# A decoder layer on eight cores: the list of units laid anew, and a buffer zeroed by ScalarE

## The chip, the cores and the metric

One Trainium2 chip; the program runs on 8 of its cores at once, each on 4 of the 32 batch entries. The metric is the device time of the slowest core, in microseconds (us). The kernel before was timed in three runs, and its profile is one further execution.

## What is computed

One decoder layer on x [32, 100, 256], with a context [32, 1444, 64] for the cross attention. Each of the three parts adds its result to x:

```python
x = x + attn(layernorm(x))            # 32 query heads, 8 key heads of 64; rope; causal; a sink per head
x = x + xattn(layernorm(x), ctx_512)  # 16 heads of 16; causal, so rows 0 to 99 of the context count
x = x + ffn(layernorm(x))             # 704 wide
...
xr = (x / scale)[:, idx]; qx = fp8(xr / scale_x)      # activations: reordered, rounded to fp8
Wr = W[:, idx];           qw = fp8(Wr / w_scale)      # weights too, with a scale a row
y  = qx * scale_x @ (qw * w_scale).T * scale          # gate, up and down
t  = silu(g) * u
```

All products are float32 in the reference.

## The kernel before, in words

**Work and groups.** A core takes its 4 batch entries as two groups of two (group 0 and group 1). Float32 products are made of three f16 ones: each operand is split into a high half (f16) and a low one (the rest), and hi x hi, lo x hi and hi x lo are added in PSUM (`product`, L519). ScalarE makes the high halves, VectorE or GpSimd the low ones.

**One list sets the order on every engine.** `ORDER` (lines 62 to 126) has 327 entries `(group, unit)`. Each engine, SyncE (SP) for the transfers among them, walks through it with its own `part` function and does its share of each unit; it waits only on semaphores of its data and buffers:

```python
def run(eng, part):
    for at in ORDER:
        g, unit = at
        part(at, g, g % 2, unit)
```

So an engine can't pass a unit whose share waits. PSUM has three wide slots (two banks) and two narrow ones, handed out in turn in the order of the list.

**The units that the change and the prediction speak of.**
- `wload n`: SP loads a piece of a weight, 256 KB, to one of 12 stages, which lie in the space of the queries (`QA`) and of the cross keys (`XK`) that are needed later. A stage is used again when an earlier piece has been split. `wsplit n`: ScalarE makes the high half (L773), VectorE the low half (L1119).
- `load`, `ln 1`, `nrm 1`, `xT 1`: the rows of x; VectorE's statistics (L1151 to L1158), GpSimd's reciprocal root (L987), VectorE's normalised rows (L1166), TensorE's turned rows (L661), halved by ScalarE (L843) and VectorE (L1097). In `nrm 1` GpSimd also adds the output bias to x (L993).
- `onehot`, `count d`, `count u`: reorder indices as 0/1 rows (VectorE), counted by TensorE, taken from PSUM by VectorE (L1140) and ScalarE (L778). In `count u` GpSimd also starts the two first indirect gathers of feed-forward weight rows (L920).
- `qk n` (ten a group): a block of four heads of queries or keys. TensorE makes it, ScalarE adds the bias (L851, two passes), VectorE makes the rope products with cosine and sine (L1209, L1210), GpSimd their two sums (L1000, L1001). `split n`: ScalarE makes the high half of the sums (L859), VectorE or GpSimd the low half (L365, GpSimd's for group 1 and for `split 0`), SP writes the block to a scratch in DRAM. `kload` and `qload j` bring it back, heads laid out for the scores. `v b`: values, taken from PSUM by VectorE (L1217).
- `M a b j`: scores of eight heads for the row maxima (TensorE L543, VectorE's maximum L1225). `mT a b`: the maxima turned (L687), then stored as mask rows (SP L479). `S a b j`: the scores again, turned, with the maxima in them (TensorE L563 to L567), exponentials by ScalarE (L872). `V a b j` (L590, L1255 to L1263), `OT` (turned outputs, L601), `Y` (output projection, L519). With `c` instead of `a` the same for the cross attention.
- `mask rows n`, `scale rows n`, `round rows n`, `turn rows n`: the feed-forward weights, eight blocks of rows: GpSimd masks them (and gathers the next), VectorE finds their scales (L1064 to L1070), ScalarE takes absolute values (L788), VectorE rounds (L1075, L1079), GpSimd finishes them (L970, L975), TensorE turns them.
- `xk`, `xkload`: the cross keys, and SP's eight transfers (L499) that lay them out in `XK`, of which all the rest must be zero. `xzero` makes it zero: GpSimd's `memset` of 128x3200 float32 (L938), after the last weight split, since weight stages lie there. SP (L490) and TensorE (L541) wait for it through the semaphore `xqk_zero`. `xv`, `xq`: values and queries of the cross attention.
- `ln 2`, `ln 3`, `y`, `qT`, `G`, `U`, `h`, `hk`, `tq`, `tT`, `D`: norms and the feed-forward part; they fill the end.

Of the kernel before, what the change touches and what calls it, by code (L numbers as in the profile page):

```python
# [1412 lines left out]
```

## Time and profile before

| | us |
|---|---|
| median of the 3 runs | 251.82 |
| the runs | 250.92, 251.82, 269.2 |
| the profiled execution | 251.15 |
| its span on the slowest core (core 5) | 248.8 |
| spans of the eight cores | 247.2 to 248.8 |

The span reaches from the first to the last instruction; 2.35 us of the profiled execution's time lie outside it. Times in the rows below count from the span's start, on core 5. PE is TensorE's matmul, PEld its weight load, DVE VectorE, ACT ScalarE, POOL GpSimd, SP SyncE. In a timeline's row stand the start, the duration, the engine, the line, the operation, the output and its inputs by the program's names, the shape, and in brackets the idle time of that engine just before and what ended it.

### The profile page before, as it was taken

What the parts mean: (1) busy time and instruction counts of PE and PEld (TensorE: products, weight loads), DVE (VectorE), ACT (ScalarE), POOL (GpSimd) and SP (SyncE); (2) the same over time, 40 slices, a digit from 0 to 9 for tenths busy, and PEclk for the clock granted to TensorE, in tenths of its full rate; (3) what the DMA queues carried; (4) which work ended last, traced back from release to release, by engine and by line L of the source; (5) the groups of instructions that cost most, each with busy time, mean ns of one, the idle gap of its engine ahead of it and who ended that gap; (6) DMA issues with size and microseconds to landing.
All of it is one profiled execution on the core that took longest, in us unless ns stands there. A gap on an engine that the chain in (4) does not pass through costs nothing.

```text
span 248.4 us, 4746 instructions; the slowest of 8 cores (247.2 to 248.8 us)
## 1 busy us (share of the span) xinstructions
PE 179.4 (72%) x1692; PEld 152.1 (61%) x1692; DVE 192.0 (77%) x437; ACT 104.0 (42%) x236; POOL 121.4 (49%) x125
## 2 busy tenths in 40 slices
PE   0065745647367999899987999999999897760703
PEld 0052624636356889698866879999988776740401
DVE  0396897798989698989989788662699798989581
ACT  3114564435246497846133555371342234442211
POOL 3146567793987987879860062514130334403000
PEclk9999599799889999999999999999999999995555
DMA  5965855545764157783401021000100000000000
GB/s 103 236 231 150 273 164 148 145 124 129 166 181 109 57 129 197 214 178 98 91 9 35 4 61 40 26 1 3 25 11 1 5 0 6 16 0 16 0 16 16
DMA packets 24416, 21.20 MB, mean 85 GB/s; under 512 B 16370, under 2 KB 20314, under 8 KB 24394
## 3 DMA queue, kind: packets, MB, share of 16 engines
q1 hardware_dynamic: 23850, 19.47, 29.6%
q0 software_dynamic: 544, 1.44, 2.4%
q8 instruction: 13, 0.21, 0.4%
q14 instruction: 9, 0.07, 0.1%
HBM read 15.88 MB, written 4.51 MB: 82 GB/s over the span
## 4 chain that ended last, share of the span: by engine, by line
DVE 47%; PE 24%; issue 13%; POOL 7%; ACT 5%; DMA 2%; SPq 1%; DVEq 0%; ACTq 0%; POOLq 0%
PE slot L590 7%; PE slot L519 3%; DVE rope L1210 3%; DVE row_max_a L1225 3%; POOL rope_sums L1000 3%; DVE rope L1209 2%; DVE attn_out L1263 2%; PE slot L571 2%; PE slot L563 2%; DVE attn_outT_lo L1097 2%; DVE wo_lo L1119 2%; DVE row_max_c L1225 2%; DVE ffn_rows L1079 2%; PE slot L743 2%; DMA maskT_m<-neg_max_a 2%
## 5 line engine op out<-in xcount | busy, mean ns | idle before, releaser
L519 PE MATMUL slot<-xT_hi,wqk_hi 128*128 128x200 f16 x80 | 22.5, 282 | 19.8 <-DVE wqk_lo L1119 7.9
L1000 POOL TENSOR_TENSOR rope_sums<-rope 128x200 f32<-128x200 f32 x20 | 21.6, 1078 | 13.8 <-DVE rope L1210 13.2
L970 POOL TENSOR_TENSOR ffn_rows<-ffn_rows 128x512 f32<-128x512 f32 (+2 forms) x8 | 11.6, 1450 | 34.1 <-DVE ffn_rows L1079 34.1
L590 PE MATMUL slot<-V,probs 100*100 100x68 f32 x256 | 25.0, 251 | 0.0
L590 PEld LDWEIGHTS slot<-V,probs 100*100 100x100 f32 x256 | 24.1, 168 | 0.9 <-issue 0.3
L519 PEld LDWEIGHTS slot<-xT_hi,wqk_hi 128*128 128x128 f16 x80 | 8.7, 109 | 22.7 <-issue 12.5
L519 PE MATMUL slot<-xT_lo,wqk_hi 128*128 128x200 f16 x80 | 22.5, 282 | 0.0
L519 PE MATMUL slot<-xT_hi,wqk_lo 128*128 128x200 f16 x80 | 22.5, 281 | 0.0
L987 POOL TENSOR_TENSOR rstd<-var_eps,half 100x1 f32<-100x1 f32 (+1 forms) x10 | 6.4, 636 | 25.7 <-DVE var_eps L1158 25.7
L872 ACT ACTIVATE probs<-slot 100x800 f32<-100x800 f32 x16 | 13.3, 834 | 11.5 <-PE slot L567 11.5
L543 PE MATMUL slot<-maskM,idb 100*100 100x400 bf16 x48 | 16.9, 352 | 1.4 <-issue 0.5
L519 PE MATMUL slot<-wo_hi,attn_outT_hi 128*100 128x256 f16 x64 | 17.5, 273 | 0.5 <-DVE wo_lo L1119 0.5
L859 ACT ACTIVATE split<-rope_sums 128x400 f16<-128x400 f32 x20 | 10.6, 532 | 17.0 <-POOL rope_sums L1001 13.5
L851 ACT ACTIVATE rope<-slot,bqk 128x200 f32<-128x200 f32 x40 | 14.7, 421 | 6.9 <-PE slot L519 6.7
L519 PE MATMUL slot<-wo_hi,attn_outT_lo 128*100 128x256 f16 x64 | 17.4, 273 | 0.0
L519 PE MATMUL slot<-wo_lo,attn_outT_hi 128*100 128x256 f16 x64 | 17.4, 272 | 0.0
L1225 DVE TENSOR_REDUCE row_max_a<-slot 100x8 f32<-100x800 f32 x16 | 16.2, 1026 | 0.5 <-PE slot L547 0.4
L661 PE MATMUL slot<-id,XN 100*128 100x100 f32 x16 | 3.0, 296 | 16.7 <-DVE XN L1166 15.3
L1210 DVE TENSOR_TENSOR rope<-rope,sinT 128x400 f32<-128x400 f32 x20 | 14.8, 740 | 0.0
L590 PE MATMUL slot<-XV,xprobs 100*100 100x68 f32 x128 | 12.6, 252 | 1.9 <-issue 1.9
L975 POOL TENSOR_TENSOR qT_tT<-ffn_rows,ffn 128x512 f16<-128x512 f32 (+2 forms) x8 | 13.7, 1709 | 0.6
L590 PEld LDWEIGHTS slot<-XV,xprobs 100*100 100x100 f32 x128 | 12.0, 168 | 2.4 <-issue 2.1
(205 smaller groups left out, 588.6 us busy)
## 6 DMA issues: line engine op xcount, KB each, us to landing
rotated_qk<-split SPq DMA_DIRECT2D x20, 200.0 KB, 2.0
QA<-rotated_qk SPq DMA_DIRECT2D x32, 100.0 KB, 3.0
XK<-in_woT SPq DMA_DIRECT2D x8, 256.0 KB, 3.7
QA<-in_wqkT SPq DMA_DIRECT2D x6, 256.0 KB, 8.7
maskT_m<-in_maskT SPq DMA_DIRECT2D x2, 625.0 KB
XK<-in_wqkT SPq DMA_DIRECT2D x4, 256.0 KB, 4.4
KA<-rotated_qk SPq DMA_DIRECT2D x8, 100.0 KB, 2.6
ffn_rows<-in_w_down SPq DMA_DIRECT2D x2, 352.0 KB, 3.3
```

The source lines that it names most:

```text
L519: ins = pe.matmul(out, a(x), b(y), start=(first and i == 0), stop=(last and i == len(pairs) - 1))
L543: pe.matmul(tile(at, *t)[0:T, k, 0:4 * T], idb[0:T, :], maskM[:], start=True, stop=False)
L590: ins = pe.matmul(tile(at, *t)[0:T, n // 4, (n % 4) * W:(n % 4) * W + W], PR[kind][:, p, n * T:(n + 1) * T], v, start=True, stop=True)
L851: ins = act.activation(ab[:, n % 2, h, :], tile(at, *unit)[:, 0, h * N:(h + 1) * N], ACT.Identity, bias=bqk[:, 2 * u + h:2 * u + h + 1])
L859: act.activation(R[n % 2][:, 0:2, :], rsum[:, n % 2, :, :], ACT.Copy).then_inc(rope_hi, 1)
L872: act.activation(PR[kind][:, j % 2 if kind == "a" else 0, :].rearrange("p (k n) -> p k n", k=2), tile(at, *unit)[0:T, :, 0:4 * T], ACT.Exp ...
L970: pool.tensor_tensor(w, w, wf[2][0:rows, 0:m * cols], ALU.subtract).then_inc(row_sub, 1)
L975: pool.tensor_tensor(wq[0:rows, 0:m * cols].rearrange("p (m n) -> p m n", m=m), w.rearrange("p (m n) -> p m n", m=m), cnt.unsqueeze(1).bro ...
L987: pool.tensor_tensor(rstd[n][:, c], ve[n][:, c], half[:, c], ALU.pow).then_inc(ln_rstd[n], 1)
L1000: pool.tensor_tensor(rsum[:, k, 0, :], abcos[:, k, 0, :], ab[:, k, 1, :], ALU.subtract)
L1210: dve.tensor_tensor(ab[:, k], ab[:, k], sinT[:].unsqueeze(1).broadcast_to([P, 2, N]), ALU.mult).then_inc(rope_rot, 1)
L1225: dve.tensor_reduce(mx[kind][b][:, 8 * j:8 * j + 8], ps[0:T, :, 0:4 * T].rearrange("p k (h n) -> p k h n", n=T), AX.X, ALU.max).then_inc(f ...
```

## The change

1. The list of units is laid anew. It has the same 327 entries. The order of the early part and of the middle differs in many places; from `xq 0` of group 1 on in few (`tq 1` ahead of `D 0` of group 0, `qT 1` of group 1 ahead of its `tT 0`, group 0's `D 1` and some norms moved by a few places).
2. `xzero` is ScalarE's now: two `activation` operations that copy a constant table times 0.0, each over half of the buffer. The waits for it count to 2.
3. ScalarE begins with a `Copy` of one number to a tile of its own.

```diff
 ORDER = (
-    (0, ('wload', 1)), (0, ('load',)), (0, ('zero',)), (0, ('ln', 1)), (0, ('wsplit', 1)), (0, ('nrm', 1)),
-    (0, ('wload', 0)), (1, ('load',)), (0, ('wload', 11)), (0, ('wsplit', 0)), (1, ('ln', 1)), (0, ('xT', 1)),
-    (0, ('wload', 5)), (0, ('wload', 2)), (0, ('onehot',)), (0, ('wload', 3)), (0, ('wload', 10)), (0, ('qk', 0)),
-    (0, ('wload', 4)), (0, ('wsplit', 3)), (0, ('qk', 1)), (0, ('later',)), (0, ('wsplit', 10)), (0, ('split', 0)),
-    (0, ('wsplit', 2)), (0, ('count', 'd')), (0, ('wload', 6)), (1, ('nrm', 1)), (0, ('count', 'u')),
-    (0, ('wload', 16)), (0, ('wload', 8)), (0, ('wsplit', 11)), (0, ('qk', 2)), (0, ('split', 1)), (0, ('qk', 3)),
-    (0, ('wload', 7)), (0, ('wload', 9)), (0, ('wsplit', 4)), (0, ('wsplit', 5)), (0, ('wsplit', 6)), (0, ('v', 0)),
-    (0, ('split', 2)), (0, ('qk', 4)), (0, ('split', 3)), (0, ('kload',)), (0, ('wsplit', 7)), (0, ('qk', 5)),
-    (0, ('wsplit', 9)), (0, ('split', 4)), (0, ('qk', 6)), (0, ('v', 1)), (0, ('split', 5)), (0, ('wsplit', 8)),
-    (0, ('qk', 7)), (0, ('wsplit', 16)), (0, ('mask rows', 0)), (0, ('qload', 0)), (0, ('split', 6)),
-    (0, ('split', 7)), (0, ('qk', 8)), (0, ('qk', 9)), (1, ('xT', 1)), (0, ('scale rows', 0)), (0, ('M', 'a', 1, 0)),
-    (0, ('qload', 1)), (0, ('cload',)), (0, ('split', 8)), (1, ('qk', 0)), (0, ('split', 9)), (0, ('qload', 2)),
-    (0, ('round rows', 0)), (0, ('wload', 13)), (0, ('qload', 3)), (1, ('qk', 1)), (0, ('wload', 14)),
-    (0, ('M', 'a', 0, 0)), (1, ('v', 0)), (0, ('wload', 12)), (0, ('mask rows', 1)), (1, ('split', 0)),
-    (1, ('qk', 2)), (0, ('M', 'a', 0, 1)), (0, ('wload', 17)), (1, ('split', 1)), (0, ('wsplit', 13)), (1, ('qk', 3)),
...
-    (1, ('qload', 3)), (0, ('xzero',)), (0, ('scale rows', 4)), (1, ('M', 'a', 0, 0)), (0, ('round rows', 4)),
-    (1, ('M', 'a', 0, 1)), (0, ('xk',)), (0, ('nrm', 2, 0)), (0, ('xkload',)), (1, ('M', 'a', 0, 2)),
...
+    (0, ('wload', 1)), (0, ('load',)), (0, ('zero',)), (0, ('wload', 0)), (0, ('wsplit', 1)), (0, ('wload', 11)),
+    (0, ('wload', 2)), (0, ('wload', 3)), (0, ('ln', 1)), (0, ('nrm', 1)), (1, ('load',)), (0, ('wload', 6)),
+    (0, ('wload', 4)), (0, ('wsplit', 0)), (0, ('xT', 1)), (0, ('wload', 5)), (0, ('onehot',)), (0, ('wsplit', 3)),
+    (0, ('wload', 10)), (0, ('qk', 0)), (0, ('later',)), (0, ('wsplit', 2)), (0, ('wsplit', 11)), (0, ('qk', 1)),
+    (0, ('wsplit', 4)), (0, ('split', 0)), (0, ('count', 'd')), (0, ('wload', 9)), (0, ('qk', 2)), (0, ('wsplit', 5)),
+    (0, ('split', 1)), (0, ('wload', 8)), (0, ('qk', 3)), (1, ('ln', 1)), (0, ('wsplit', 6)), (0, ('count', 'u')),
+    (0, ('wload', 7)), (0, ('split', 2)), (0, ('wsplit', 10)), (1, ('nrm', 1)), (0, ('cload',)), (0, ('qk', 4)),
+    (0, ('split', 3)), (0, ('wsplit', 7)), (0, ('kload',)), (0, ('qk', 5)), (0, ('wsplit', 8)), (0, ('split', 4)),
+    (0, ('qk', 6)), (0, ('split', 5)), (0, ('qk', 7)), (0, ('v', 0)), (0, ('wsplit', 9)), (0, ('qload', 0)),
+    (0, ('split', 6)), (0, ('qk', 8)), (0, ('split', 7)), (0, ('qload', 1)), (0, ('wload', 16)),
+    (0, ('mask rows', 0)), (0, ('v', 1)), (0, ('qk', 9)), (1, ('xT', 1)), (0, ('split', 8)), (0, ('scale rows', 0)),
+    (1, ('v', 0)), (0, ('round rows', 0)), (0, ('split', 9)), (0, ('M', 'a', 0, 0)), (1, ('qk', 0)),
+    (0, ('M', 'a', 0, 1)), (1, ('qk', 1)), (0, ('qload', 2)), (0, ('qload', 3)), (0, ('wload', 13)),
+    (0, ('mask rows', 1)), (0, ('ctxT',)), (0, ('wload', 17)), (0, ('wload', 12)), (0, ('wsplit', 16)),
...
+    (0, ('scale rows', 1)), (0, ('mT', 'a', 0, 0)), (0, ('wload', 15)), (0, ('round rows', 1)), (0, ('M', 'a', 1, 2)),
+    (0, ('wsplit', 13)), (1, ('split', 2)), (1, ('split', 3)), (0, ('M', 'a', 1, 3)), (0, ('wload', 22)),
...
+    (1, ('M', 'a', 1, 0)), (0, ('OT', 'a', 1, 3)), (0, ('xk',)), (1, ('qload', 3)), (0, ('mask rows', 4)),
+    (0, ('xzero',)), (0, ('scale rows', 4)), (1, ('M', 'a', 0, 1)), (1, ('M', 'a', 1, 1)), (0, ('xkload',)),
+    (0, ('ln', 2, 0)), (0, ('round rows', 4)), (0, ('nrm', 2, 0)), (0, ('Y', 'a', 1, 0)), (0, ('ln', 2, 1)),
...
 )
...
-                        sp.wait_ge(xqk_zero, 1)
+                        sp.wait_ge(xqk_zero, 2)
...
-                        pe.wait_ge(xqk_zero, 1)
+                        pe.wait_ge(xqk_zero, 2)
...
+            act.wait_ge(fills, 1)
+            act.activation(first_act[:], half[0:1, 0:1], ACT.Copy)
...
+                elif what == "xzero":
+                    act.wait_ge(const_ld, 16 * len(consts))
+                    act.wait_ge(lo_done, len(splits))
+                    for k in range(2):
+                        x = XKs[:].bitcast(F32)[:, k * XH * N // 2:(k + 1) * XH * N // 2]
+                        act.activation(x.rearrange("p (k n) -> p k n", n=N), cosT[:].unsqueeze(1).broadcast_to([P, XH // 2, N]), ACT.Copy,
+                                       scale=0.0).then_inc(xqk_zero, 1)
...
-                elif what == "xzero":
-                    pool.wait_ge(lo_done, len(splits))
-                    pool.memset(XKs[:].bitcast(F32), 0.0).then_inc(xqk_zero, 1)
```

## Rows read from the trace of the kernel before

**Rows 1.** Windows, core 5: window, length, busy PE, PEld, DVE, ACT, POOL; clock, DMA, GB/s.

```profile
17.00:80.00 63.00, 43.60 (x317) 34.81 (x318) 54.06 (x96) 29.32 (x73) 44.65 (x45) 0.81 0.58 153
80.00:182.00 102.00, 97.37 (x982) 86.17 (x981) 81.88 (x200) 51.78 (x121) 55.12 (x50) 1.00 0.29 74
120.00:135.00 15.00, 12.08 (x116) 10.18 (x116) 13.48 (x31) 3.57 (x12) 8.57 (x7) 1.00 0.23 53
182.00:223.00 41.00, 34.30 (x361) 29.52 (x358) 36.30 (x89) 14.64 (x30) 12.80 (x12) 1.00 0.02 5
```

**Rows 2.** Timeline of VectorE, 26 to 70 us: the rows after idle time over 1 us.

```profile
26.15 1.45 DVE L1119 SCALAR_TENSOR_TENSOR wqk_lo<-QA,wqk_hi 128x512 f16<-128x512 f32 x1 [2.15 <-ACT wqk_hi L773]
...
30.55 0.69 DVE L1119 SCALAR_TENSOR_TENSOR wv_lo<-XK,wv_hi 128x512 f16<-128x512 f32 x1 [1.04 <-ACT wv_hi L773]
...
49.99 0.95 DVE L365 TENSOR_TENSOR split<-rope_sums,split 128x400 f16<-128x400 f32 x1 [1.64 <-ACT split L859]
...
58.61 0.58 DVE L365 TENSOR_TENSOR split<-rope_sums,split 128x400 f16<-128x400 f32 x1 [1.09 <-ACT split L859]
...
69.92 0.69 DVE L1119 SCALAR_TENSOR_TENSOR wo_lo<-XK,wo_hi 128x512 f16<-128x512 f32 x1 [1.84 <-ACT wo_hi L773]
```

**Rows 3.** Timeline of all engines, 45 to 49.4 us.

```profile
45.02 0.68 DVE L1217 SCALAR_TENSOR_TENSOR V<-slot,bv_bc 100x512 f32<-100x512 f32 x1
...
45.17 3.65 POOL L1000 TENSOR_TENSOR rope_sums<-rope 128x200 f32<-128x200 f32 x1 [1.00 <-DVE rope L1210]
...
48.78 0.60 POOL L1001 TENSOR_TENSOR rope_sums<-rope 128x200 f32<-128x200 f32 x1
```

**Rows 4.** Timeline of TensorE: `S a 0 0` of group 0, `xq 0` of group 1.

```profile
80.36 0.33 PE L563 MATMUL slot<-maskT_m,idb 103*100 103x400 bf16 x1
...
181.68 0.22 PE L519 MATMUL slot<-xT_hi,wxq_hi 128*128 128x100 f16 x1
```

**Rows 5.** Timeline of all engines, 15.2 to 16.6 us.

```profile
15.27 0.74 DVE L1151 BATCH_NORM_STATS2 stats<-X 100x6 f32<-100x256 f32 x2
15.79 0.50 ACT L843 ACTIVATE xT_hi<-slot 128x400 f16<-128x400 f32 x1 [3.00 <-PE slot L661]
...
16.44 0.17 DVE L1158 TENSOR_SCALAR var_eps<-mv 100x2 f32<-100x2 f32 x1
16.52 0.57 DVE L1097 TENSOR_TENSOR xT_lo<-slot,xT_hi 128x400 f16<-128x400 f32 x1
```

**Rows 6.** Timeline of GpSimd, 29 to 34 us.

```profile
29.25 1.27 POOL L993 TENSOR_TENSOR X<-X,bo_bc 100x512 f32<-100x512 f32 x1 [2.20 <-DVE XN L1166]
30.70 1.60 POOL L920 DMA_INDIRECT ffn_rows<-in_w_gate,idx_d  x1 [0.17 <-issue]
32.57 0.96 POOL L920 DMA_INDIRECT ffn_rows<-in_w_up,idx_d  x1 [0.27 <-issue]
```

**Rows 7.** Timeline of all engines, 121 to 125.3 us: the zeroing and `scale rows 4`.

```profile
121.37 2.76 POOL L938 MEMSET XK<- 128x3200 f32 x1
...
122.45 1.72 DVE L1070 TENSOR_SCALAR wr<-wr 128x2 f32<-128x2 f32 x1
...
124.22 0.91 ACT L788 ACTIVATE ffn_rows<-ffn_rows,wr 128x256 f32<-128x256 f32 x2 [5.07 <-DVE wr L1070]
...
125.16 0.43 DVE L1075 TENSOR_SCALAR ffn_rows<-ffn_rows 128x512 f32<-128x512 f32 x1 [0.99 <-ACT ffn_rows L788]
```

**Rows 8.** Lines by form, core 5: busy us, mean ns of one, idle before.

```profile
L788 ACT ACTIVATE ffn_rows<-ffn_rows,wr 128x704 f32<-128x704 f32 x2 | 1.8, 875 | 0.0
```

**Rows 9.** Timeline of SP's queue, 120 to 140 us.

```profile
127.97 5.12 SPq L499 DMA_DIRECT2D XK<-xsplit  x8
```

**Rows 10.** Timeline of TensorE, 128 to 133 us.

```profile
128.26 0.39 PE L661 MATMUL slot<-id,XN 100*128 100x100 f32 x2 [0.98 <-DVE XN L1166]
...
132.34 0.26 PE L687 MATMUL slot<-id,row_max_a 100*32 100x100 f32 x1 [0.83 <-DVE V L1217]
```

**Rows 11.** Timeline of ScalarE, its first row.

```profile
0.74 1.28 ACT L773 ACT_TABLE_LOAD   x1 [0.74 <-PEq L1403]
```

More of the change, by code:

```diff
@@ L73 @@
-    (0, ('split', 7)), (0, ('qk', 8)), (0, ('qk', 9)), (1, ('xT', 1)), (0, ('scale rows', 0)), (0, ('M', 'a', 1, 0)),
-    (0, ('qload', 1)), (0, ('cload',)), (0, ('split', 8)), (1, ('qk', 0)), (0, ('split', 9)), (0, ('qload', 2)),
-    (0, ('round rows', 0)), (0, ('wload', 13)), (0, ('qload', 3)), (1, ('qk', 1)), (0, ('wload', 14)),
-    (0, ('M', 'a', 0, 0)), (1, ('v', 0)), (0, ('wload', 12)), (0, ('mask rows', 1)), (1, ('split', 0)),
[7 rows of a table removed]
-    (0, ('wsplit', 12)), (1, ('qk', 6)), (0, ('wload', 18)), (0, ('wload', 21)), (1, ('split', 5)),
[3 rows of a table removed]
@@ L88 @@
-    (0, ('wload', 20)), (1, ('split', 6)), (0, ('wsplit', 17)), (0, ('wsplit', 19)), (0, ('V', 'a', 1, 1)),
-    (0, ('wsplit', 18)), (1, ('split', 7)), (0, ('mask rows', 3)), (0, ('S', 'a', 1, 2)), (0, ('turn rows', 2)),
[3 rows of a table removed]
-    (1, ('split', 9)), (0, ('turn rows', 3)), (0, ('mask rows', 4)), (1, ('M', 'a', 1, 0)), (0, ('wsplit', 21)),
-    (0, ('ln', 2, 0)), (0, ('xv', 0)), (0, ('OT', 'a', 1, 2)), (1, ('M', 'a', 1, 1)), (0, ('OT', 'a', 1, 3)),
-    (1, ('qload', 3)), (0, ('xzero',)), (0, ('scale rows', 4)), (1, ('M', 'a', 0, 0)), (0, ('round rows', 4)),
[30 rows of a table removed]
+    (0, ('wload', 1)), (0, ('load',)), (0, ('zero',)), (0, ('wload', 0)), (0, ('wsplit', 1)), (0, ('wload', 11)),
@@ new lines @@
+    (1, ('v', 0)), (0, ('round rows', 0)), (0, ('split', 9)), (0, ('M', 'a', 0, 0)), (1, ('qk', 0)),
+    (0, ('M', 'a', 0, 1)), (1, ('qk', 1)), (0, ('qload', 2)), (0, ('qload', 3)), (0, ('wload', 13)),
+    (0, ('mask rows', 1)), (0, ('ctxT',)), (0, ('wload', 17)), (0, ('wload', 12)), (0, ('wsplit', 16)),
+    (1, ('cload',)), (1, ('split', 0)), (0, ('M', 'a', 1, 0)), (0, ('turn rows', 0)), (0, ('M', 'a', 1, 1)),
+    (1, ('split', 1)), (1, ('qk', 2)), (1, ('qk', 3)), (0, ('M', 'a', 0, 2)), (0, ('M', 'a', 0, 3)),
@@ new lines @@
+    (0, ('scale rows', 1)), (0, ('mT', 'a', 0, 0)), (0, ('wload', 15)), (0, ('round rows', 1)), (0, ('M', 'a', 1, 2)),
+    (0, ('wsplit', 13)), (1, ('split', 2)), (1, ('split', 3)), (0, ('M', 'a', 1, 3)), (0, ('wload', 22)),
+    (1, ('qk', 4)), (1, ('qk', 5)), (0, ('S', 'a', 0, 0)), (0, ('wload', 19)), (0, ('S', 'a', 0, 1)),
+    (0, ('mT', 'a', 1, 0)), (0, ('V', 'a', 0, 0)), (0, ('wsplit', 12)), (0, ('S', 'a', 0, 2)), (0, ('V', 'a', 0, 1)),
+    (0, ('wsplit', 15)), (1, ('split', 4)), (0, ('wload', 14)), (0, ('OT', 'a', 0, 0)), (0, ('wsplit', 17)),
@@ new lines @@
+    (0, ('V', 'a', 0, 2)), (0, ('OT', 'a', 0, 1)), (1, ('split', 5)), (0, ('mask rows', 2)), (0, ('S', 'a', 0, 3)),
+    (0, ('wsplit', 19)), (1, ('qk', 6)), (0, ('S', 'a', 1, 0)), (0, ('turn rows', 1)), (0, ('scale rows', 2)),
+    (0, ('V', 'a', 0, 3)), (0, ('S', 'a', 1, 1)), (0, ('round rows', 2)), (0, ('OT', 'a', 0, 2)), (1, ('qload', 0)),
+    (0, ('wload', 18)), (1, ('qload', 1)), (0, ('OT', 'a', 0, 3)), (0, ('V', 'a', 1, 0)), (0, ('S', 'a', 1, 2)),
+    (0, ('wsplit', 22)), (0, ('wsplit', 14)), (0, ('wload', 20)), (0, ('mask rows', 3)), (0, ('wload', 21)),
@@ L126 @@
+    (1, ('qk', 7)), (0, ('wsplit', 18)), (0, ('V', 'a', 1, 1)), (1, ('split', 6)), (0, ('turn rows', 2)),
+    (0, ('S', 'a', 1, 3)), (1, ('split', 7)), (0, ('scale rows', 3)), (0, ('round rows', 3)), (0, ('wsplit', 21)),
[35 rows of a table added]
 )
@@ L276, in build @@
         wr = sb("wr", [P, 2, 4], F32)
+        first_act = sb("first_act", [1, 1], F32)
         wsb = FS[:, 4 * F:4 * F + 2 * P].rearrange("p (m n) -> p m n", m=2)
```

73 rows, old and new, of the table ORDER are left out of this document.

## The prediction

> **What bounds the kernel now.** I began with the windows view of the slowest core, cut where the bound changes [rows 1]. From 17 to 80 us VectorE is busy 54.06 of 63 us and TensorE 43.60, at a granted clock of 0.81: VectorE sets the pace there, and its idle time is what a new order can take away. From 80 to 182 us TensorE is busy 97.37 of 102 us at full clock: only its 4.63 us of gaps can go. Of these 2.92 lie in 120 to 135 us, where VectorE is busy 13.48 of 15 us. From 182 us on the work hangs on a chain: neither engine is full (34.30 and 36.30 of 41 us).
>
> Next I read VectorE's timeline in the first stretch for the idle time in brackets [rows 2]: 2.15, 1.04, 1.64, 1.09 and 1.84 us, together 7.76 of the 8.94 us that it idles in 17 to 80. Every one of the five names ScalarE: VectorE's next item subtracts a half that ScalarE makes. So the question is what ScalarE waited for, and for the 1.64 us GpSimd's timeline tells it [rows 3]. One of its two sums for a rotary block, 128x200, took 3.65 us there from 45.17, the next one 0.60. The long one ran while VectorE worked without a pause, on group 0's values from 45.02 and on what followed. The sum's end released ScalarE's half, and VectorE stood still for it.
>
> The Trainium skill (SBUF — State Buffer, section "Who interferes with whom") says that a VectorE operation with two SBUF inputs and a GpSimd operation that reads SBUF want the same read interface, and that the one issued first keeps it for the whole instruction. The 3.65 against 0.60 us agree with it. By that rule a sum is starved wherever VectorE's queue of such operations has no break, whatever the list says; that is rival B.
>
> **The change part by part.** The sum is made against the profiled execution's own 251.15 us (span 248.8 and 2.35 around it); the median of the three runs is 251.82, 0.67 more.
>
> *Early part of the list.* The same units are there, so no engine's work ahead of the first `S a 0 0` (80.36 us [rows 4]) changes except by one group-1 unit noted below; only waits do.
> - The 2.15 and 1.04 us [rows 2] come from ScalarE standing behind the first `split` and the two `count` copies before it may halve weights. In the new list weight splits 2 and 11 come ahead of that, so their halves are ready. But `split 0` and `count d` now stand before `qk 2` on ScalarE, and VectorE's next products need `qk 2`. Ends: all 3.19 us go, or all stay. I take 2.5 as staying (the 2.15, since the same pass waits for the same sums, and some 0.35 for the copy), so −0.7.
> - The 1.64 us [rows 2]: `v 0`, `wsplit 9` stand now right before `split 6`, and `v 0` reads its product from PSUM, so the sums get a break. Ends 0 and −1.64; I take −1.1, as the starved sum of [rows 3] shows that one such operation (there was one at 45.02) doesn't always give it.
> - The 1.09 us goes with ScalarE's half of `split 8` ahead of `scale rows 0`, whose ScalarE part waits for VectorE: −1.1 (ends 0, −1.09).
> - The 1.84 us is the wait for a stage that was loaded late: `wsplit 13` needs `wload 13`, which SP issues only behind query loads. In the new list `wsplit 16`, whose load stands eighteen units ahead of it, has that place and `wsplit 13` comes after `M a 1 2`: −1.8 (ends 0, −1.84).
> - `ln 1` of group 1 moves from before the first `xT` to after `qk 3`. It stood from 15.27 to 16.61 us in a time when VectorE had nothing else [rows 5], as its next operation needs TensorE's turned rows; this cover goes, and its 1.33 us fall among work that bounds. The turned rows' own subtraction could begin at best at 16.29 instead of 16.52 (ScalarE's half runs 15.79 to 16.29). So +1.33 − 0.23 = +1.1; ends 0 and +1.33.
> - `count u` and group 1's `nrm 1` move behind `qk 3`, and with them GpSimd's two gathers and its bias add, 1.60, 0.96 and 1.27 us, in before one block from 29.25 to 33.53, 4.28 long with its gaps [rows 6]. Now they stand between sums of `qk 3` and `qk 4`, and the queue behind them is all sums. ScalarE's half of `split 3` and then VectorE wait for these. Ends: 0 if the gathers slip in while VectorE works off weight splits 6 and 10, and 4.28 if nothing covers them. I take +0.6, near the lower end, since VectorE has splits 6, 7 and 10 (0.69 each, as at 30.55 [rows 2]) and the products between.
>
> Early: −0.7 −1.1 −1.1 −1.8 +1.1 +0.6 = −3.0, with ends −7.76 (every named wait gone, no new one) and +1.33 + 4.28 = +5.6 (every wait stays and both new costs fall due).
>
> *The zeroed buffer.* The memset takes GpSimd 2.76 us from 121.37, and VectorE's scalings of 2 numbers a row, which started at 122.45, end with it at 124.17 [rows 7]: 1.72 us for an operation on 128x2. ScalarE's pass on the weight rows starts only then, and VectorE idles 0.99 us until 125.16. With GpSimd free I take 1.5 us of the hold as gone (1.72 less 0.17, what one on 100x2 takes at 16.44 [rows 5]), and 1.0 of idle, as two reductions for row maxima now stand behind `scale rows 4`. ScalarE's two operations write 1600 columns each. No row has that width; two passes of 256 columns take 0.91 us [rows 7], 455 ns each, and one of 704 takes 875 ns [rows 8], so a column costs 420 / 448 = 0.94 ns and 1600 of them 875 + 896 × 0.94 = 1720 ns, 3.4 us for both, by estimate. ScalarE's 5.07 us without work before its pass at 124.22 [rows 7] hide them; with that cover gone they cost up to 3.4 us (they stand in front of `scale rows 4`'s pass). The memset waited for the same last weight split, so the wait is none that is new. `xk` moves ahead of `scale rows 4` and `xkload` ahead of `nrm 2 0`; its eight issues take SP 5.12 us from 127.97 [rows 9], and behind them on SP now stand the mask rows of group 1's `mT`, and nothing needs these before `S a 0 0` of group 1. A wait of SP for the two zeroings there would hold those; it is covered while the zeroings are done by then.
>
> TensorE's largest gaps there, 0.98 and 0.83 us [rows 10], hang on VectorE's late rows. With these sooner by 2.5 us they close, so in this stretch TensorE can gain at most its 2.92 us. Mid: −2.5; ends 0 and −4.63 (every gap from 80 to 182).
>
> *The rest.* From `xq 0` of group 1 (181.68 us [rows 4]) the list differs by a few places only, and what stands there is a chain: 0 (ends −0.5 and +0.5). The ScalarE `Copy` on one number at the start: ScalarE's table load stands at 0.74 us already [rows 11], before any weight is there: 0.
>
> Sum: 251.15 − 3.0 − 2.5 = 245.65, that is 245.7 us. Faster by over 2% (about what a measurement of this kernel can tell) begins at 246.8, slower at 256.9.
>
> **The rivals.**
> - B, the order moves the starved sums but doesn't end them. For it: the 3.65 us stood with a PSUM operation close by [rows 3]. Against: the idle times of [rows 2] have four causes, not one. The 3.19 and 1.64 us stay; of −1.09 and −1.84 the moved `ln 1` takes back 1.1 and the gathers 0.6, and the rest (1.2) goes to a sum that is starved at another place, at up to 3.05 us (3.65 − 0.60); early 0; TensorE then meets the same late rows and gains 0.5: 250.6.
> - C, slower: GpSimd's block of gathers and bias add has no cover. Its place is between the sums of `qk 3` and `qk 4`, its price 4.28 us [rows 6], and it decides when the gathers start with no weight split left for VectorE ahead of `split 3`. Early −1.09 − 1.84 + 1.1 + 4.28 = +2.5, mid −0.5: 253.2.
> - D, all of the named idle time of VectorE and all gaps of TensorE go: −7.76 + 1.1 − 4.63 = −11.3, so 239.8. Against: `split 0` still stands ahead on ScalarE.
> - That the zeroing on ScalarE does nothing for VectorE belongs to B: the 0.5 is then all.
>
> **How the numbers follow.** The forecast 0.50, B 0.23, C 0.12, D 0.15. The forecast's own range is 243 to 248.5, and some 0.65 of it lies below 246.8, which gives 0.32; with D 0.47 faster. Within 2%: 0.18 + 0.23 and half of C, 0.47. Slower by over 2% is the other half of C, with an uncovered zeroing beside it (253.2 + 3.4 = 256.6 and somewhat above): 0.06. The range leaves out half of D below and a part of C above: 240.5 to 253.5.
>
> **What would show it.** TensorE's first matmul of `S a 0 0` would stand near 77.4 us instead of 80.36, and `xq 0` of group 1 near 176. VectorE's idle before `split 6`, `split 8` and a weight split in 60 to 75 us would be under 0.6 us each. No VectorE row on 128x2 would last over 0.5 us in `scale rows 4`, and TensorE would have under 1 us of gaps in the stretch that answers to 120 to 135. From `xq 0` of group 1 to the end it would take 67.1 us, as before (248.8 − 181.68). Wrong: a gap of over 2 us on VectorE near `split 3` (C), sums over 2 us at `split 5` or `split 6` (B), or ScalarE's zeroing late enough to hold `scale rows 4` or the cross keys' loads.

## The result, and the profile after

The changed kernel takes 259.79 us (median of 4 runs, 257.89 to 260.34) against 254.07 for the kernel before timed beside it. Two of the four runs of the kernel before (256.33 and 269.2 us) fell in a slower state of the chip, and such runs are left out of every ratio here. Against the other two (250.92 and 251.82) the ratio is 1.032, with a 95% interval of 1.022 to 1.042. The changed kernel is slower by 3%, where 2.4% faster was forecast. Its profiled execution took 257.89 us, 6.74 more than that of before. Durations below are of core 5 in both (span 255.7; the slowest core has 255.9).

The windows view, cut at the marks that the prediction named (columns as in [rows 1]):

```profile
17.00:79.00 62.00, 39.78 (x312) 30.40 (x310) 51.13 (x95) 28.79 (x74) 47.37 (x44) 0.81 0.56 150
79.00:186.10 107.10, 99.70 (x969) 88.30 (x970) 86.44 (x201) 54.16 (x120) 55.35 (x51) 0.97 0.29 72
85.00:95.00 10.00, 7.67 (x57) 6.23 (x56) 8.46 (x20) 6.66 (x14) 6.50 (x7) 0.83 0.47 127
112.00:122.00 10.00, 7.38 (x63) 6.81 (x63) 8.05 (x15) 2.67 (x7) 5.19 (x6) 0.83 0.50 95
```

The part between the first `S a 0 0` and group 1's `xq 0` (from here on "the middle") is 107.1 us long; before it was 101.3 on this core (181.68 − 80.36 [rows 4]). TensorE is idle 7.4 us of it, and its clock is no longer full throughout: 0.97 on average, 0.83 around 90 and around 117 us. TensorE's timeline names the places:

```profile
78.96 0.34 PE L564 MATMUL slot<-maskT_m,idb 103*100 103x400 bf16 x1 [1.24 <-DMA maskT_m<-neg_max_a]
...
87.52 0.54 PE L602 MATMUL slot<-id,attn_out 100*128 100x100 f32 x4 [2.33 <-DVE attn_out L1272]
...
116.48 0.56 PE L602 MATMUL slot<-id,attn_out 100*128 100x100 f32 x4 [2.35 <-DVE X L1282]
...
186.10 0.21 PE L520 MATMUL slot<-xT_hi,wxq_hi 128*128 128x100 f16 x1
```

The reader is to see two gaps of over 2 us, ahead of `OT a 0 0` and of `OT a 1 1`, each ended by VectorE. Before, this core had none over 1 us from 80 to 182 us ([rows 10] are the largest; the other cores had none over 1.03). Over all eight cores the middle's median is 101.7 us before and 107.3 after (first matmul to first matmul in each trace), `S a 0 0` starts at 78.9 in both, and from `xq 0` to the end of the span it is 67.1 before and 67.5 after. So all but 0.4 us of the loss lies in the middle.

What VectorE did before the second gap, in the timeline of all engines:

```profile
111.84 1.66 POOL L979 TENSOR_TENSOR ffn_rows<-ffn_rows 128x512 f32<-128x512 f32 x1 [2.43 <-DVE ffn_rows L1088]
112.28 1.65 DVE L1218 TENSOR_TENSOR rope<-rope,cosT 128x400 f32<-128x400 f32 x1
113.58 1.48 POOL L984 TENSOR_TENSOR qT_tT<-ffn_rows,ffn 128x512 f16<-128x512 f32 x1
113.85 1.63 DVE L1219 TENSOR_TENSOR rope<-rope,sinT 128x400 f32<-128x400 f32 x1
115.41 0.68 DVE L1128 SCALAR_TENSOR_TENSOR wxq_lo<-XK,wxq_hi 128x512 f16<-128x512 f32 x1
...
116.02 0.41 DVE L1282 SCALAR_TENSOR_TENSOR X<-slot,X 100x256 f32<-100x256 f32 x1
```

GpSimd rounds weight block 3 (L979, L984). The new list puts `qk 8` of group 1 and weight splits 21 and 20 right behind it, ahead of the residual that empties the slot of `Y a 0 0`. Each rope product (0.57 us elsewhere in this trace) ends 0.4 us after the rounding that it stands beside: 1.65 and 1.63 us. The residual comes at 116.02, and `OT a 1 1`, which takes that slot, 0.05 us after its end. The clock, at full until then, falls after the gap: granted 0.59 to 0.72 in 116 to 122 us on all eight cores, with 1.00 from 80 to 182 us on all eight before. TensorE's clock has two levels, 2.4 and 1.2 GHz; a mean between 1.00 and 0.50 is a mixture of them.

The Trainium skill (SBUF — State Buffer, section "Who interferes with whom") says that not the operation's shape but the order of issue decides which of VectorE and GpSimd is blocked. Here the trace agrees: GpSimd came first (111.84 against 112.28) and took 1.66 us, VectorE's product nearly trebled.

Ahead of the first gap stand four rope products, the first of them from 79.34 us, and behind them VectorE's five operations for `mT a 1 0`, which the new list puts ahead of `V a 0 0` (its timeline):

```profile
80.00 1.64 DVE L1219 TENSOR_TENSOR rope<-rope,sinT 128x400 f32<-128x400 f32 x1
...
84.03 0.24 DVE L1242 TENSOR_SCALAR neg_max_a<-slot 32x100 bf16<-32x100 f32 x1
...
86.68 0.69 DVE L1272 TENSOR_TENSOR attn_out<-slot,rden_a 100x512 f32<-100x512 f32 x1
```

Three of the products take 1.64, 1.31 and 1.31 us beside GpSimd's rounding and halves; the outputs that `OT a 0 0` waits for come last. In the kernel before they came at 84.64, ahead of `mT a 1 0`.

The zeroed buffer did what it should (timeline of all engines; compare [rows 7]):

```profile
125.04 2.97 ACT L791 ACTIVATE XK<-cosT 128x1600 f32<-128x1600 f32 x2
...
127.28 0.16 DVE L1079 TENSOR_SCALAR wr<-wr 128x2 f32<-128x2 f32 x1
...
127.89 0.90 ACT L801 ACTIVATE ffn_rows<-ffn_rows,wr 128x256 f32<-128x256 f32 x2
...
130.00 0.43 DVE L1084 TENSOR_SCALAR ffn_rows<-ffn_rows 128x512 f32<-128x512 f32 x1
```

The two operations take 2.97 us (3.4 were estimated), the scaling of 128x2 is down from 1.72 to 0.16, and VectorE has no idle time ahead of the rounding.

Early, VectorE's idle times have moved more than gone (its timeline; compare [rows 2]):

```profile
26.06 0.58 DVE L1218 TENSOR_TENSOR rope<-rope,cosT 128x400 f32<-128x400 f32 x1 [2.20 <-ACT rope L864]
...
33.16 0.58 DVE L366 TENSOR_TENSOR split<-rope_sums,split 128x400 f16<-128x400 f32 x1 [0.95 <-ACT split L872]
...
41.47 0.95 DVE L366 TENSOR_TENSOR split<-rope_sums,split 128x400 f16<-128x400 f32 x1 [2.85 <-ACT split L872]
...
49.96 0.95 DVE L366 TENSOR_TENSOR split<-rope_sums,split 128x400 f16<-128x400 f32 x1 [1.63 <-ACT split L872]
...
68.21 0.58 DVE L1218 TENSOR_TENSOR rope<-rope,cosT 128x400 f32<-128x400 f32 x1 [1.22 <-ACT rope L864]
```

### The profile page after: what moved, and what is told of

It is laid out like the page before. It is cut to its first block, busy times and chain, and to the rows that moved or that the text cites. A ratio compares the mean times of both kernels' runs of the same rounds, so it can differ in the third digit from the quotient of the medians.

```text
span 255.9 us, 4746 instructions; the slowest of 8 cores (253.2 to 255.9 us)
## 1 busy us (share of the span) xinstructions
PE 189.0 (74%) x1692; PEld 159.7 (62%) x1692; DVE 196.8 (77%) x437; ACT 107.9 (42%) x239; POOL 122.5 (48%) x124
## 4 chain that ended last, share of the span: by engine, by line
DVE 38%; PE 33%; issue 12%; POOL 10%; ACT 4%; SPq 1%; DMA 1%; DVEq 0%; POOLq 0%; ACTq 0%
PE slot L520 8%; PE slot L591 7%; DVE rope L1219 3%; POOL rope_sums L1009 3%; DVE rope L1218 3%; PE slot L744 3%; DVE row_max_a L1234 2%; PE slot L564 2%; PE slot L602 2%; DVE row_max_c L1234 2%; PE slot L572 2%; DVE ffn L1116 1%; POOL rope_sums L1010 1%; DVE ffn_rows L1142 1%; PE slot L567 1%
## 5 line engine op out<-in xcount | busy, mean ns | idle before, releaser
L520 PE MATMUL slot<-xT_hi,wqk_hi 128*128 128x200 f16 x80 | 24.9, 311 | 11.6 <-ACT rope L864 7.0
L979 POOL TENSOR_TENSOR ffn_rows<-ffn_rows 128x512 f32<-128x512 f32 (+2 forms) x8 | 13.0, 1622 | 31.2 <-DVE ffn_rows L1088 31.2
L1009 POOL TENSOR_TENSOR rope_sums<-rope 128x200 f32<-128x200 f32 x20 | 19.6, 982 | 15.7 <-DVE rope L1219 15.7
L520 PE MATMUL slot<-xT_lo,wqk_hi 128*128 128x200 f16 x80 | 24.9, 312 | 0.0
L520 PE MATMUL slot<-xT_hi,wqk_lo 128*128 128x200 f16 x80 | 24.7, 309 | 0.0
L1218 DVE TENSOR_TENSOR rope<-rope,cosT 128x400 f32<-128x400 f32 x20 | 15.6, 778 | 6.3 <-ACT rope L864 6.3
L520 PEld LDWEIGHTS slot<-xT_hi,wqk_hi 128*128 128x128 f16 x80 | 9.8, 123 | 14.5 <-ACT rope L864 7.4
L544 PE MATMUL slot<-maskM,idb 100*100 100x400 bf16 x48 | 17.9, 372 | 0.5 <-issue 0.5
L1219 DVE TENSOR_TENSOR rope<-rope,sinT 128x400 f32<-128x400 f32 x20 | 17.6, 882 | 0.0
L1010 POOL TENSOR_TENSOR rope_sums<-rope 128x200 f32<-128x200 f32 x20 | 14.6, 732 | 0.0
L548 PEld LDWEIGHTS slot<-KA,QA 128*100 128x100 f16 x128 | 12.4, 147 | 2.4 <-issue 0.2
```

The lines of the kernel that those rows point to most:

```text
L520: ins = pe.matmul(out, a(x), b(y), start=(first and i == 0), stop=(last and i == len(pairs) - 1))
L544: pe.matmul(tile(at, *t)[0:T, k, 0:4 * T], idb[0:T, :], maskM[:], start=True, stop=False)
L548: ins = pe.matmul(tile(at, *t)[0:T, k, h * T:(h + 1) * T], QA[:, head, columns(b)], KA[:, head // 4, columns(b)], start=False, stop=(h == 3))
L979: pool.tensor_tensor(w, w, wf[2][0:rows, 0:m * cols], ALU.subtract).then_inc(row_sub, 1)
L1009: pool.tensor_tensor(rsum[:, k, 0, :], abcos[:, k, 0, :], ab[:, k, 1, :], ALU.subtract)
L1010: pool.tensor_tensor(rsum[:, k, 1, :], abcos[:, k, 1, :], ab[:, k, 0, :], ALU.add).then_inc(rope_sum, 1)
```

## The experiments

All twelve have the zeroing on ScalarE and the `Copy`; only lists differ where nothing else is said. The table gives the start of `S a 0 0` and the length of the middle (medians over eight cores of each trace; core 0 for e10_splits_ahead, whose median is 105.2) and the ratio to the kernel before with its interval. The interval of e10_splits_ahead rests on two runs and that of e14_norm_behind on three.

| run | S a 0 0, us | middle, us | ratio |
|---|---|---|---|
| before | 78.9 | 101.7 | |
| changed kernel | 78.9 | 107.3 | 1.032 (1.022 to 1.042) |
| e1_zero_alone | 78.6 | 100.1 | no interval; two runs, 249.61 and 249.85 us |
| e2_early_new | 78.8 | 100.8 | 0.997 (0.994 to 1.001) |
| e3_late_new | 78.9 | 106.1 | 1.025 (1.018 to 1.032) |
| e4_qk8_ahead | 78.1 | 109.2 | 1.032 (1.023 to 1.041) |
| e6_both_moves | 77.8 | 107.8 | 1.026 (1.019 to 1.033) |
| e7_two_spots | 78.0 | 105.0 | 1.017 (1.011 to 1.023) |
| e8_short_rounding | 78.1 | 104.4 | 1.012 (1.004 to 1.020) |
| e10_splits_ahead | 79.2 | 105.0 | 1.017 (1.009 to 1.025) |
| e11_spots_again | 79.2 | 104.0 | 1.012 (1.008 to 1.015) |
| e12_bias_late | 76.9 | 101.0 | 0.998 (0.994 to 1.001) |
| e13_two_terms | 80.8 | 101.0 | 1.002 (1.000 to 1.004) |
| e14_norm_behind | 77.0 | 101.0 | 0.994 (0.991 to 0.997) |

**Which part of the change.** e1_zero_alone has the list of before. e2_early_new has the new order up to the first `S a 0 0` and the old one from there (below), e3_late_new the reverse:

```diff
 ORDER = (
-    (0, ('wload', 1)), (0, ('load',)), (0, ('zero',)), (0, ('ln', 1)), (0, ('wsplit', 1)), (0, ('nrm', 1)),
...
+    (0, ('wload', 1)), (0, ('load',)), (0, ('zero',)), (0, ('wload', 0)), (0, ('wsplit', 1)), (0, ('wload', 11)),
...
     (0, ('S', 'a', 0, 0)), (0, ('S', 'a', 0, 1)), (0, ('V', 'a', 0, 0)), (0, ('S', 'a', 0, 2)),
...
```

> The list of before, with the zeroing on ScalarE and the first Copy. Theory M (the time is lost in the middle of the new list: VectorE is held by GpSimd at two places, TensorE runs dry for over 2 us there, and its clock falls to half): no stretch at half clock between the first S a 0 0 and S c 1 0, time 249 to 252 us, that is 0 to 2.5 us below before. Theory Z (the zeroing on ScalarE costs: 3 us in front of scale rows 4, SP and TensorE waiting for two signals): 253 us or more, and idle time on VectorE ahead of round rows 4.

> The new list up to the first S a 0 0, the old list from there on. Theory M: from S a 0 0 to group 1's xq 0 101 to 102 us as in before, no half clock there; S a 0 0 near 79 us; time within 2 us of before (249 to 253). Theory E (the early part of the new list costs, in what it leaves behind for the middle): 256 us or more, with the middle at 105 us or more.

> The old list up to the first S a 0 0, the new list from there on, zeroing on ScalarE. Theory M (the new list loses its time between S a 0 0 and group 1's xq 0): that part takes 106 to 109 us on most cores against 100.1 with the old list and the same zeroing, with TensorE gaps over 2 us near 86 and 113 us and a half clock behind each; time 256 to 260. Theory P (only the new early part together with the new late one loses time, as each half alone fits): middle 102 or less, time within 2 us of before.

The zeroing alone shortens the middle by 1.2 to 1.6 us on every core: it gains, theory Z falls. The new early part alone is level with before: theory E falls. The new late part behind the old early one costs 6.0 us of the middle against the 100.1 of e1_zero_alone: the loss lies in the order of the middle. The gap ahead of `OT a 1 1` is there again (2.36 us, at 113.8 on core 5). The one ahead of `OT a 0 0` isn't; in its place there is one of 1.85 us at 91, which the transfer of the mask rows for `S a 1 0` ended. VectorE's timeline of e3_late_new tells why:

```profile
78.96 0.57 DVE L1219 TENSOR_TENSOR rope<-rope,sinT 128x400 f32<-128x400 f32 x1
...
81.05 0.25 DVE L1242 TENSOR_SCALAR neg_max_a<-slot 32x100 bf16<-32x100 f32 x1 [0.55 <-PE slot L688]
...
83.74 0.69 DVE L1272 TENSOR_TENSOR attn_out<-slot,rden_a 100x512 f32<-100x512 f32 x1
```

The four products take 0.57 us each there, GpSimd's rounding beside them is held instead (3.44 us), and VectorE is ready for `mT a 1 0` before TensorE is. So the new place of `mT a 1 0` alone makes no gap; the held products ahead of it have a share in the first one.

**The place of one unit.** e4_qk8_ahead has the first move, e6_both_moves both:

```diff
-    (1, ('split', 7)), (0, ('scale rows', 3)), (0, ('round rows', 3)), (0, ('wsplit', 21)), (1, ('qk', 8)),
+    (1, ('split', 7)), (1, ('qk', 8)), (0, ('scale rows', 3)), (0, ('round rows', 3)), (0, ('wsplit', 21)),
...
-    (0, ('S', 'a', 0, 1)), (0, ('mT', 'a', 1, 0)), (0, ('V', 'a', 0, 0)), (0, ('wsplit', 12)), (0, ('S', 'a', 0, 2)),
+    (0, ('S', 'a', 0, 1)), (0, ('V', 'a', 0, 0)), (0, ('wsplit', 12)), (0, ('S', 'a', 0, 2)), (0, ('mT', 'a', 1, 0)),
```

> The changed kernel with one unit moved: qk 8 of group 1 ahead of scale rows 3 instead of behind round rows 3. Theory M: its two products on VectorE take 0.6 to 1.0 us each instead of 1.65 and 1.63, TensorE's gap of 2.4 us ahead of OT a 1 1 and the half clock near 117 us go, and the time falls by 2 to 4 us against the changed kernel (254 to 257). Theories Z and E: within 1 us of the changed kernel.

> The changed kernel with two units moved: qk 8 as in the run beside it, and mT a 1 0 of group 0 back behind S a 0 2, so that VectorE does V a 0 0 first. Theory M: the gap of 1.3 to 2.3 us ahead of OT a 0 0 and the half clock near 90 us go too; time 251 to 254 us, about before; the middle 102 to 103 us. Theories Z and E: 257 us or more.

In e4_qk8_ahead the products shrank as expected (1.00 and 0.56 us), but the gap stayed. The timeline of all engines, core 5:

```profile
114.30 1.64 POOL L979 TENSOR_TENSOR ffn_rows<-ffn_rows 128x512 f32<-128x512 f32 x1 [2.49 <-DVE ffn_rows L1088]
114.75 1.75 DVE L1128 SCALAR_TENSOR_TENSOR wxq_lo<-XK,wxq_hi 128x512 f16<-128x512 f32 x1
116.03 1.60 POOL L984 TENSOR_TENSOR qT_tT<-ffn_rows,ffn 128x512 f16<-128x512 f32 x1
116.42 0.41 DVE L1282 SCALAR_TENSOR_TENSOR X<-slot,X 100x256 f32<-100x256 f32 x1
...
116.88 0.93 PE L602 MATMUL slot<-id,attn_out 100*128 100x100 f32 x4 [2.85 <-DVE X L1282]
```

The low half of weight split 20 took the place of the products: 1.75 us instead of 0.68, and TensorE waits 2.85. So theory M named the wrong culprit: it isn't that one unit; another operation with two SBUF inputs that stands there is held as well. Being held makes 1.07 us of this gap. The rest is VectorE's own work ahead of the residual: it is still scaling the rows of block 3 (until 114.22) when TensorE runs dry (114.03). The middle grew to 109.2 with the half clock: five of the eight cores spend 10 to 17 us of it at half, where seven spend 6.8 us in the changed kernel. The three cores of e4_qk8_ahead that spend 6.8 us have middles of 106.8 to 107.2.

In e6_both_moves the rope products ahead of `V a 0 0` are still held (1.64, 1.31 and 1.31 us on core 5), yet the gap ahead of `OT a 0 0` is gone (it starts at 84.54): that gap took both, the held products and `mT a 1 0` ahead of `V a 0 0`. But one of 1.53 us opens ahead of `OT a 0 1`, the half clock near 90 us stays, and the gap ahead of `OT a 1 1` is 2.85 us as in e4_qk8_ahead. Its time was missed too: 257.8 us, where 251 to 254 was expected.

**The mechanism, from both sides.** e8_short_rounding keeps the list and takes GpSimd's rounding away; e10_splits_ahead puts two weight splits behind the rounding in the old list.

```diff
+                    if n == 3:                                            # e8_short_rounding
+                        pool.tensor_tensor(w[:, 0:2], w[:, 0:2], wf[2][0:rows, 0:2], ALU.subtract).then_inc(row_sub, 1)
...
+                        pool.tensor_tensor(wq[0:rows, 0:2], w[:, 0:2], cnt[:, 0:2], ALU.mult).then_inc(row_q, 1)
...
-    (0, ('wsplit', 22)), (1, ('kload',)), (0, ('Y', 'a', 0, 0)),                  # e10_splits_ahead
+    (0, ('wsplit', 22)), (0, ('wsplit', 21)), (0, ('wsplit', 20)), (1, ('kload',)), (0, ('Y', 'a', 0, 0)),
```

> The changed kernel with its list untouched; GpSimd's two rounding operations of weight block 3 take 2 columns instead of 512, so the rounding of that block is left out. Theory M2: the two products of qk 8 take 0.56 to 0.7 us each (1.65 and 1.63 in the changed kernel), VectorE's eviction of Y a 0 0 comes 2 us sooner, TensorE's gap ahead of OT a 1 1 falls under 1 us, the half clock near 117 us goes; time 2.5 to 4.5 us under the changed kernel. If the products are late for another reason: they stay over 1 us and the gap stays.

> The old list with the zeroing on ScalarE, and weight splits 21 and 20 moved from behind V a 1 3 to between split 22 and Y a 0 0 of group 0, that is behind the rounding of block 3. Theory M2: the two low halves are held by GpSimd's rounding (1.2 to 1.75 us each instead of 0.7 to 0.8), the residual of Y a 0 0 is 2 to 2.8 us late, TensorE runs dry for over 2 us ahead of OT a 1 1, the clock falls to half near 115 to 120 us, middle 103 to 104.5 us against 100.1. If VectorE has slack there: middle 100 to 101.

e8_short_rounding, timeline of all engines:

```profile
110.65 0.57 POOL L980 TENSOR_TENSOR ffn_rows<-ffn_rows 128x2 f32<-128x2 f32 x1 [2.42 <-DVE ffn_rows L1094]
111.09 0.57 DVE L1224 TENSOR_TENSOR rope<-rope,cosT 128x400 f32<-128x400 f32 x1
...
111.57 0.57 DVE L1225 TENSOR_TENSOR rope<-rope,sinT 128x400 f32<-128x400 f32 x1
...
112.66 0.42 DVE L1288 SCALAR_TENSOR_TENSOR X<-slot,X 100x256 f32<-100x256 f32 x1
...
113.14 0.56 PE L602 MATMUL slot<-id,attn_out 100*128 100x100 f32 x4 [0.21 <-DVE X L1288]
```

The products are at 0.57, the gap is 0.21 us, and the clock stays at 1.00 in 112 to 122 us; the middle is 2.9 us shorter, with the other spot (a gap of 2.32 us ahead of `OT a 0 0`) untouched. e10_splits_ahead, timeline of core 0:

```profile
111.79 1.26 DVE L1128 SCALAR_TENSOR_TENSOR wxo_lo<-XK,wxo_hi 128x512 f16<-128x512 f32 x1
112.58 1.59 POOL L984 TENSOR_TENSOR qT_tT<-ffn_rows,ffn 128x512 f16<-128x512 f32 x1
112.97 1.74 DVE L1128 SCALAR_TENSOR_TENSOR wxq_lo<-XK,wxq_hi 128x512 f16<-128x512 f32 x1
...
115.10 0.83 PE L602 MATMUL slot<-id,attn_out 100*128 100x100 f32 x4 [2.99 <-DVE X L1282]
```

Two units moved in the old list make the same gap (2.99 us), a granted clock of 0.74 in 112 to 125 us and a middle of 105.0 instead of 100.1, somewhat more than expected. Of the 3.0 us that the two low halves take there, 1.6 us is being held (0.68 each without it). Both runs bear out M2 for the second gap: e8_short_rounding takes 2.14 us off it, the time by which its two products shrank. Its time fell by more than expected (2.1% by the two ratios, 5.2 us), of which the middle accounts for 2.9.

**Laying the spots back.** e7_two_spots moves the weight splits behind the evictions as well; e11_spots_again is the same without the move of splits 17 and 19.

```diff
-    (0, ('wsplit', 21)), (1, ('kload',)), (0, ('wsplit', 20)), (0, ('Y', 'a', 0, 0)),
+    (1, ('kload',)), (0, ('Y', 'a', 0, 0)),
...
+    (0, ('V', 'a', 1, 3)), (0, ('wsplit', 20)),
...
+    (1, ('M', 'a', 1, 0)), (0, ('wsplit', 21)),
...
+    (0, ('OT', 'a', 0, 1)), (0, ('wsplit', 15)), (0, ('wsplit', 12)),
...
+    (1, ('split', 6)), (0, ('wsplit', 17)), (0, ('wsplit', 19)),                  # e7_two_spots only
```

> The changed kernel with both spots laid as in the old list: qk 8 of group 1 ahead of scale rows 3, the low halves of weight splits 20 and 21 behind group 0's residual Y a 0 0; mT a 1 0 behind S a 0 2, the low halves of splits 12, 15, 17 and 19 behind OT a 0 1. Theory M2 (what costs is whatever operation with two SBUF inputs stands on VectorE between GpSimd's rounding and the eviction that TensorE waits for, the weight splits as much as the rope products, which the two earlier moves left in place): no TensorE gap over 1.5 us from 80 to 150, no half clock there, middle 101 to 103, time 249 to 253. If it is some other thing in the new middle (transfers, the order of PSUM slots): gaps stay, 256 or more.

> As the run with both spots laid as in the old list, but the low halves of weight splits 17 and 19 stay where the changed kernel has them: in that run group 0's Y a 0 0 had to wait 2.7 us for them. Theory M2: no TensorE gap over 1.5 us between S a 0 0 and 150 us, middle 101 to 103.5, time 250 to 254. If gaps over 2 us appear at yet another place, the new middle has more than these two spots.

In both the two gaps and the half clock behind them are gone, but 1 to 2% remain lost, and new gaps of over 2 us appear: middles and times were missed. In e7_two_spots `Y a 0 0` itself waits 2.71 us for a low half that was put too late. In e11_spots_again (core 0) a third spot opens: three weight splits and `qk 6` now stand beside GpSimd's mask of block 2, and the outputs of `V a 0 3` come late; on three of the eight cores the clock falls behind that gap.

```profile
92.79 1.71 POOL L966 TENSOR_TENSOR ffn_rows<-ffn_rows,mask_u 128x512 f32<-128x512 f32 x1
93.30 1.64 DVE L1218 TENSOR_TENSOR rope<-rope,cosT 128x400 f32<-128x400 f32 x1
...
97.67 0.53 PE L602 MATMUL slot<-id,attn_out 100*128 100x100 f32 x4 [2.42 <-DVE attn_out L1272]
```

Neither run could mend a spot by itself: the work that was moved out of it came too late for TensorE, or landed beside another of GpSimd's operations.

**The early part.** e12_bias_late and e14_norm_behind start from e2_early_new, e13_two_terms from e1_zero_alone.

```diff
-                elif what == "nrm" and unit[1] == 1:                       # e12_bias_late, e14_norm_behind
+                elif (g, what) == (1, "ctxT") or unit == ("nrm", 1) and g == 0:
...
-    (1, ('nrm', 1)), (0, ('cload',)), (0, ('qk', 4)),                      # e14_norm_behind
+    (0, ('cload',)), (0, ('qk', 4)), (1, ('nrm', 1)),
...
-    (1, ('xT', 1)), (0, ('scale rows', 0)), (0, ('M', 'a', 1, 0)),                # e13_two_terms
+    (1, ('xT', 1)), (0, ('split', 8)), (0, ('scale rows', 0)), (0, ('M', 'a', 1, 0)),
...
-    (1, ('split', 1)), (0, ('wsplit', 13)), (1, ('qk', 3)),
+    (1, ('split', 1)), (1, ('qk', 3)),
...
+    (0, ('M', 'a', 1, 2)), (0, ('wsplit', 13)),
```

> The new list up to S a 0 0, the old from there on (that run stood level with before), and GpSimd's bias add of group 1 moved to the unit ctxT of group 1. In the changed kernel this add took 4.55 us where it takes 1.27 alone, between the sums of qk 3 and qk 4, and VectorE idled 2.85 us for the low half of split 4. Theory L (the add is starved by VectorE's products and holds the sums): that idle time falls under 1 us, S a 0 0 starts 1 to 2.5 us sooner than 78.8, time 248 to 250. Theory G (the two gathers ahead of it are what holds): the idle time stays over 1.8 us and nothing is gained.

> The old list with the zeroing on ScalarE, with two terms of the forecast alone: weight split 13 behind M a 1 2, and split 8 ahead of scale rows 0. By the forecast's terms both idle times go (1.84 and 1.09 us) and S a 0 0 starts 2.9 us sooner than the 78.6 of the same list without them: 75.7. Theory R (S a 0 0 waits for TensorE and for the mask rows' transfers, not for VectorE alone, so that time won on VectorE is given back as a wait there): the idle times go, S a 0 0 gains under 1.2 us.

> As the run with the late bias add, and group 1's normalised rows (two operations of VectorE with one SBUF input, 0.73 us together) moved from ahead of qk 4 to right behind it. There the first sum of qk 4 took 3.04 us: it ended 0.47 us after the last of a row of six VectorE operations with two SBUF inputs. Theory T (only operations with two SBUF inputs keep GpSimd out): the sum gets in beside the two operations and takes 0.6 to 1.1 us, VectorE's idle time of 1.63 us ahead of split 4 falls under 0.5, S a 0 0 starts 0.8 to 1.6 us sooner than 76.9. Theory U (the scaling operations with one SBUF input keep it out too, as GpSimd's memset held one of 128x2 in the kernel before): the sum still takes over 2.5 us, idle time and start stay.

In the changed kernel the wait of 2.85 us ahead of `split 4` begins with GpSimd's bias add. Its timeline, and the last row of what VectorE did meanwhile without a pause:

```profile
35.19 4.55 POOL L1002 TENSOR_TENSOR X<-X,bo_bc 100x512 f32<-100x512 f32 x1
...
37.93 0.69 DVE L1128 SCALAR_TENSOR_TENSOR wqk_lo<-XK,wqk_hi 128x512 f16<-128x512 f32 x1
```

With the add gone, the first sum takes its place (e12_bias_late, the same view):

```profile
35.85 3.04 POOL L1009 TENSOR_TENSOR rope_sums<-rope 128x200 f32<-128x200 f32 x1 [0.88 <-DVE rope L1219]
...
40.05 0.96 DVE L366 TENSOR_TENSOR split<-rope_sums,split 128x400 f16<-128x400 f32 x1 [1.63 <-ACT split L872]
```

With the normalised rows behind `qk 4` the first sum gets in and the second is held (e14_norm_behind, the same view):

```profile
35.30 1.02 DVE L1175 TENSOR_SCALAR XN<-X,mv,rstd 100x256 f32<-100x256 f32 x2
35.47 0.70 POOL L1009 TENSOR_TENSOR rope_sums<-rope 128x200 f32<-128x200 f32 x1 [0.23 <-DVE rope L1219]
36.13 3.31 POOL L1010 TENSOR_TENSOR rope_sums<-rope 128x200 f32<-128x200 f32 x1
...
40.04 0.96 DVE L366 TENSOR_TENSOR split<-rope_sums,split 128x400 f16<-128x400 f32 x1 [1.06 <-ACT split L872]
```

Theory L holds by half: the wait falls by 1.2 us and `S a 0 0` comes 1.9 us sooner than in e2_early_new (the timing itself can't tell this run from before), but the sum is starved as the add was. Theory T holds for the first sum (0.70 us) and misses the rest: `S a 0 0` doesn't move. e14_norm_behind is the only version whose interval lies below 1, by 0.6%. In e13_two_terms the forecast's two terms are worth +2.2 us instead of −2.9: VectorE now waits 1.64 us for `split 8` and then 1.30 for `qk 0`, whose ScalarE pass stands behind the pass of `scale rows 0`, and where it waited for split 13 it waits 1.36 us for `qk 3`. Neither theory had named that.

## Why the prediction was wrong, point by point

- **The step that failed: "only its 4.63 us of gaps can go", and with it "Mid: −2.5; ends 0 and −4.63".** A stretch in which TensorE bounds was read as one that can only gain. It measured +5.6 (101.7 to 107.3); against e1_zero_alone +7.2. On core 5 that is 3.2 us of TensorE's busy time (99.70 against 96.53 in the trace of e1_zero_alone, the same matmuls, part of them at half clock) and 3.8 us of idle time (7.40 against 3.57). VectorE was busy 81.88 of 102 us there [rows 1], near enough to the bound that 2 us of it, held by GpSimd, became the second gap (e8_short_rounding shows it: 2.35 to 0.21 us), and the clock fell behind it. The first gap took held products and the new place of `mT a 1 0` together. The sum has a term for the zeroed buffer and none for the rest of the new order of the middle; what stands on VectorE behind each of GpSimd's operations was not worked through.
- **The term of the zeroing was right in its mechanism**, with 1.6 us in the middle instead of 2.5. Its price on ScalarE, 2.97 us, was hidden, as forecast.
- **Early, −3.0 was forecast and 0.0 came** (78.9 in both). That is what rival B had given for this part: the list moves the starved operations and doesn't end them. The 3.19 us stayed as 2.20 + 0.95 (2.5 was taken); the 1.64 came back as 1.63 at `split 7`, behind a sum of 3.04 us; the 1.84 came back by 1.22 at `qk 2`. e13_two_terms has the terms of −1.1 and −1.8 alone, and there they are worth +2.2. (The load of `wsplit 16` stands 21 units ahead of it, not eighteen; nothing hangs on it.) Rival C's place, between the sums of `qk 3` and `qk 4`, did cost 2.85 us, but its mechanism was off: not the gathers, which end at 35.16, before the products of `qk 4` do (35.96), but the bias add, starved to 4.55 us.
- **None of the rivals had the middle.** C, the slower one, gave 253.2, and the range ended at 253.5; the measured 259.79 lies beyond. The chance of 0.06 on slower by over 2% hung on an uncovered zeroing, and the zeroing was covered.
- **The rest at 0 was right** in the median (67.1 and 67.5 us); on core 5 it is 69.6, with the clock at half in 216 to 223 us, which was full there before.
- What stays open: how much of the loss the first gap makes (no run takes it alone away), why the old middle takes 100.8 us behind the new early part and 100.1 behind the old one, and which single move in e11_spots_again's 90 to 100 us would close its gap. None of these was tried.

## What to carry to other kernels

A list for several engines has to be checked for pairs: which VectorE operation with two SBUF inputs stands beside each of GpSimd's, and whether an eviction that TensorE waits for is queued behind it. In a stretch where TensorE is 95% busy, look for what could make a gap of 2 us and count the clock with it: on core 5 of the changed kernel the half clock behind two such gaps cost 3.2 us on top of them. Take a term for an idle time that a move removes only after naming what VectorE, and the engine that ended the wait, meet next.
